# A two-layer recurrent kernel (RNN, then LSTM): the LSTM's input product placed in other steps, first layer two steps further ahead

**Trace summary.** One profiled execution on the slowest core, in us unless ns is written; L12 is line 12 of the kernel. 1 busy time (PEld: TensorE's weight loads), 2 busy tenths in 40 slices (PEclk: granted clock), 3 DMA queues, 4 the chain that ended last, 5 costly groups with the idle time before them and its releaser, 6 DMA issues.

```text
span 500.0 us, 86502 instructions
## 1 busy us (share of the span) xinstructions
PE 468.5 (94%) x39380; PEld 403.0 (81%) x39380; DVE 386.4 (77%) x3180; ACT 289.8 (58%) x1810; POOL 54.6 (11%) x261
## 2 busy tenths in 40 slices
PE   7489999999999999999999999999999999999997
PEld 3478888888788888888888888888888888888886
DVE  4248888878878888887887888788777888878776
ACT  3236666666556666666655666666665666566664
POOL 1001111111011111111101111101111111110100
PEclk9759999999999999999999999999999999999999
DMA  8200000000000000000000000000000000000000
GB/s 292 99 10 11 16 18 11 14 16 15 11 17 16 9 17 17 12 14 16 17 9 17 16 11 16 16 14 11 17 16 10 16 16 12 14 17 14 11 17 11
DMA packets 29324, 11.61 MB, mean 23 GB/s; under 512 B 28368, under 2 KB 28624, under 8 KB 28880
## 3 DMA queue, kind: packets, MB, share of 16 engines
q1 hardware_dynamic: 28824, 11.06, 8.3%
q10 hardware_dynamic: 440, 0.01, 0.1%
HBM read 6.86 MB, written 2.10 MB: 18 GB/s over the span
## 4 chain that ended last, share of the span: by engine, by line
PE 82%; DVE 8%; issue 4%; ACT 3%; DMA 3%; ACTq 0%; POOL 0%; SPq 0%; DVEq 0%
PE gate_acc L465 56%; PE rnn_acc L426 15%; PE x_acc L426 11%; ACT gates L248 3%; DVE terms L334 3%; DVE gate_acc L316 2%; DMA x_mm<-x 1%; DMA lstm_b<-lstm_b_dram 1%; DVE lstm_h L348 1%; DVE bank L339 1%; DVE rnn_turned L293 1%; ACT rnn_h L242 0%; ACT bank L257 0%; DVE gates L339 0%; POOL x L208 0%
## 5 line engine op out<-in xcount | busy, mean ns | idle before, releaser
L465 PEld LDWEIGHTS gate_acc<-lstm_h,lstm_wh 128*32 128x32 f32 x32768 | 310.9, 111 | 77.5 <-DVE lstm_h L348 65.6
L465 PE MATMUL gate_acc<-lstm_h,lstm_wh 128*32 128x8 f32 x32768 | 333.2, 179 | 23.7 <-DVE lstm_h L348 16.4
L334 DVE SCALAR_TENSOR_TENSOR terms<-gates 128x16 f32<-128x16 f32 x512 | 89.7, 175 | 77.7 <-ACT gates L248 71.3
L248 ACT ACTIVATE gates<-gate_acc 128x24 f32<-128x24 f32 x512 | 97.4, 190 | 65.7 <-PE gate_acc L465 12.8
L426 PE MATMUL rnn_acc<-rnn_wh,rnn_h 128*8 128x64 f32 (+3 forms) x4224 | 112.4, 224 | 3.2 <-ACT rnn_h L242 3.1
L239 ACT ACTIVATE rnn_h<-rnn_turned 128x16 f32<-128x16 f32 x256 | 55.3, 216 | 103.3 <-DVE rnn_turned L293 102.9
L316 DVE TENSOR_TENSOR gate_acc<-x_sums,lstm_b 128x48 f32<-128x48 f32 (+1 forms) x512 | 100.2, 196 | 2.4 <-ACT tanh_o L253 1.6
L208 POOL TENSOR_TENSOR x<-x_down,rnn_h 128x16 f32<-128x16 f32 x256 | 54.1, 221 | 428.1 <-DVE y_down L356 213.2
L339 DVE SCALAR_TENSOR_TENSOR bank<-terms 128x8 f32<-128x8 f32 x512 | 89.1, 174 | 8.9
L253 ACT ACTIVATE tanh_o<-gate_acc 128x8 f32<-128x8 f32 x512 | 89.5, 175 | 11.1 <-PE gate_acc L465 1.6
L257 ACT ACTIVATE bank<-bank 128x8 f32<-128x8 f32 x512 | 83.0, 162 | 17.1 <-DVE bank L339 1.7
(11 more groups left out here) (29 smaller groups left out, 31.6 us busy)
## 6 DMA issues: line engine op xcount, KB each, us to landing
x_mm<-x_dram SPq DMA_DIRECT2D x65, 32.0 KB, 1.7
x_mm<-x SPq DMA_DIRECT2D x64, 32.0 KB, 1.8
y_dram<-y_down SPq DMA_DIRECT2D x64, 32.0 KB, 1.5
x_down<-x_dram SPq DMA_DIRECT2D x1, 1888.0 KB, 7.8
lstm_wx<-lstm_wx_dram SPq DMA_DIRECT2D x1, 1024.0 KB, 6.4
lstm_wh<-lstm_wh_dram SPq DMA_DIRECT2D x1, 1024.0 KB, 8.3
rnn_wx<-rnn_wx_dram SPq DMA_DIRECT2D x1, 256.0 KB, 2.9
rnn_wh<-rnn_wh_dram SPq DMA_DIRECT2D x1, 256.0 KB, 3.1
```

The costliest lines, as they stand in the source:

```text
L248: nc.scalar.activation(gates[k][:, 0:IFG], gate_acc[:, IFG0 + k, 0:IFG * BATCH], TANH, scale=SUM_SCALE) \
L334: nc.vector.scalar_tensor_tensor(out=terms[k][:], in0=gates[k][:, 0:2], scalar=1.0, in1=gates[k][:, 2:4], op0=ALU.add, op1=ALU.mult).then_ ...
L465: last = nc.tensor.matmul(gate_acc[LANES * j:LANES * j + LANES, b, BATCH * i:BATCH * i + BATCH], lstm_wh[:, k, j, LANES * n:LANES * n + LA ...
```

**Timings so far.**

| what | value |
|---|---|
| median of 3 runs | 500.68 us (500.17 to 503.41) |
| profiled execution, its own time | 501.76 us |
| its span | 500.0 us |
| PE busy | 468.5 us (94%) |
| PEld busy | 403.0 us (81%) |
| DVE busy | 386.4 us (77%) |
| ACT busy | 289.8 us (58%) |
| POOL busy | 54.6 us (11%) |
| granted TensorE clock, 20 to 32 us | 0.50 |
| granted TensorE clock, 100 to 490 us | 1.00 |
| PE waiting for lstm_h of DVE, whole span | 16.4 us, 63 times |
| weight loads of x_acc waiting for the DMA into x1_mm, whole span | 1.0 us, 4 times |

**Task.**

```python
# layer 0: h = tanh(h @ Wh + x_t @ Wx + b), h0 = cond        (Wx, Wh 256 x 256)
x = x + rnn(x, cond)
# layer 1: z = x_t @ Wx + b + h @ Wh                          (Wx, Wh 256 x 1024)
#   i, f, o, g = split(z); c = sig(f) * c + sig(i) * tanh(g); h = sig(o) * tanh(c)
x = x + lstm(x, cond)
return x                                                      # 8 x 256 x 256, float32
```

**Patch.** The RNN layer runs 10 steps ahead (LEAD), with BIASED = 8 as the step from which its bias comes from a matmul. The halves of the LSTM's input product go to other places: k = 0 to step p = 3, behind the gate products and ahead of the RNN step and the loop's branch; the first four blocks of k = 1 behind the RNN step p = 0, the last four behind p = 1. The RNN's own input product moves from p = 0 to p = 2. x1 has three slots; GpSimd copies a group of it into x1_mm, where a DMA did. Ahead of the loop there are ten RNN steps, not eight, and the first half of one more input product.

```diff
-LEAD = 2 * PHASES
+X1_RING = 3
+LEAD = 2 * PHASES + 2
+BIASED = 2 * PHASES
+NEXT_GROUP = 3
+SPLIT_BLOCK = BLOCK_COUNT // 2
...
-            def load_x1_mm(g):
-                sp.wait_ge(x_acc_ready, g)
-                sp.wait_ge(x1_ready, min((g + 1) * PHASES, T))
-                sp.dma_start(x1_mm[:], x1[:, g % RING]).then_inc(x1_mm_loaded, 16)
...
+            def fill_x1_mm(g):
+                pool.wait_ge(x1_ready, min(g * PHASES + PHASES, T))
+                pool.wait_ge(x_acc_ready, g)
+                nc.gpsimd.tensor_copy(x1_mm[:], x1[:, g % X1_RING]).then_inc(x1_mm_ready, PHASES)
...
                 add_x1(s)
+                if s >= PHASES and s % PHASES == PHASES - 1:
+                    fill_x1_mm(s // PHASES)
...
-                if s == LEAD - 1:
+                if s == LEAD - 2:
                     turn_x_sums(0)
...
-                if t % PHASES == PHASES - 1 and t + 1 < T:
+                if t % PHASES == PHASES - 1:
                     turn_x_sums(t // PHASES + 1)
...
-            def lstm_input(stationary, k):
-                return turned(x_acc, stationary[:, k], lambda j: lstm_wx[:, k, j], start=k == 0)
+            def lstm_input(stationary, k, first=0, end=BLOCK_COUNT):
+                blocks = slice(LANES * first, LANES * end)
+                return turned(x_acc[:, blocks], stationary[:, k], lambda j: lstm_wx[:, k, j, blocks], start=k == 0)
...
                     lstm_step(n, p)
+                    if p == 2:
+                        pe.wait_ge(x_mm_loaded, first * (16 // PHASES) + (16 - 16 // PHASES))
+                    if p == PHASES - 1:
+                        pe.wait_ge(x_sums_ready, first + (2 * PHASES - 1))
+                        pe.wait_ge(x1_mm_ready, first + (2 * PHASES - 1))
+                        lstm_input(x1_mm[:], 0)
+                    rnn_step(n + (LEAD - 1), p + LEAD, x_mm[:] if p == 2 else None)
                     if p == 0:
-                        pe.wait_ge(x_mm_loaded, n * (16 // PHASES) + (16 - 16 // PHASES))
-                    rnn_step(n + (LEAD - 1), p + LEAD, x_mm[:] if p == 0 else None)
+                        lstm_input(x1_mm[:], 1, 0, SPLIT_BLOCK)
                     if p == 1:
-                        pe.wait_ge(x1_mm_loaded, first * (16 // PHASES) + (16 - 16 // PHASES))
-                        lstm_input(x1_mm[:], 0)
-                    if p == 2:
-                        lstm_input(x1_mm[:], 1).then_inc(x_acc_ready, 1)
+                        lstm_input(x1_mm[:], 1, SPLIT_BLOCK, BLOCK_COUNT).then_inc(x_acc_ready, 1)
...
             for s in range(LEAD):
-                if s == LEAD - 3:
+                if s == LEAD - 4:
                     pe.wait_ge(lstm_wx_scaled, len(GATE_RUNS) * HALVES)
                     pe.wait_ge(x1_ready, PHASES)
                     lstm_input(x1[:, 0], 0)
-                if s == LEAD - 2:
+                if s == LEAD - 3:
                     lstm_input(x1[:, 0], 1).then_inc(x_acc_ready, 1)
...
-                if s < LEAD - 4:
+                if s < PHASES:
                     keep_warm(spare_bank, 3)
...
+            pe.wait_ge(x_sums_ready, PHASES)
+            pe.wait_ge(x1_mm_ready, PHASES)
+            lstm_input(x1_mm[:], 0)
             pe.wait_ge(o_put, 1)
```

More of the change, by code:

```diff
@@ L66, in two_layer_program @@
         x1_mm = sbuf("x1_mm", [128, HALVES, LANES])
-        x1 = sbuf("x1", [128, RING, HALVES, LANES])
+        x1 = sbuf("x1", [128, X1_RING, HALVES, LANES])
         rnn_h = sbuf("rnn_h", [128, PHASES, HALVES, LANES])
@@ L102, in two_layer_program @@
         x_mm_loaded = sem("x_mm_loaded")
-        x1_mm_loaded = sem("x1_mm_loaded")
         slot_free = [sem(f"slot_free{r}") for r in range(RING)]
@@ L120, in two_layer_program @@
         x1_ready = sem("x1_ready")
+        x1_mm_ready = sem("x1_mm_ready")
         x_acc_ready = sem("x_acc_ready")
@@ L137, in two_layer_program @@
         y_ready = sem("y_ready")
-        FIRST_X, NEXT_X = 2, 3 + RING
+        FIRST_X, NEXT_X = NEXT_GROUP, 2 * NEXT_GROUP
         def cols(p):
@@ L145, in ring, with x1_ring @@
             return s // PHASES % RING
+        def x1_ring(s):
+            return s // PHASES % X1_RING
         block = ctx.enter_context(nc.Block())
@@ L156, in _ @@
             sp.dma_start(lstm_wh[:], lstm_wh_d).then_inc(lstm_wh_loaded, 16)
-            sp.dma_start(x_mm[:], x[:, RING]).then_inc(x_mm_loaded, 16)
+            sp.dma_start(x_mm[:], x[:, NEXT_GROUP]).then_inc(x_mm_loaded, 16)
             sp.wait_ge(parts_zeroed, 1)
@@ L182, in _ @@
                     store(g - 1)
-                load_x1_mm(g + 1)
-                load_x_mm(g + RING + 1)
+                load_x_mm(g + NEXT_GROUP + 1)
             store(GROUPS - 1)
@@ L188, in _ @@
                 sp.wait_ge(slot_free[r], 16 + 16 * GROUPS // RING)
-            sp.wait_ge(x1_mm_loaded, 16 * GROUPS)
             sp.wait_ge(x_mm_loaded, 16 * (GROUPS + 1))
@@ L197, in add_x1 @@
                 g, p = s // PHASES, s % PHASES
-                if p == 0 and g == RING:
+                if p == 0 and g == X1_RING:
                     pool.wait_ge(x_acc_ready, 1)
[L201 to L205, removed]
+                if g >= X1_RING:
+                    pool.wait_ge(y_ready, s - X1_RING * PHASES + 1)
                 pool.wait_ge(rnn_h_ready, s + 2)
-                nc.gpsimd.tensor_tensor(x1[:, ring(s), :, cols(p)], x_down[:, g, :, cols(p)],
+                nc.gpsimd.tensor_tensor(x1[:, x1_ring(s), :, cols(p)], x_down[:, g, :, cols(p)],
                                         rnn_h[:, (s + 1) % PHASES, :, cols(p + 1)], ALU.add).then_inc(x1_ready, 1)
+            def fill_x1_mm(g):
+                pool.wait_ge(x1_ready, min(g * PHASES + PHASES, T))
+                pool.wait_ge(x_acc_ready, g)
+                nc.gpsimd.tensor_copy(x1_mm[:], x1[:, g % X1_RING]).then_inc(x1_mm_ready, PHASES)
             pool.wait_ge(x_loaded, 16)
@@ L217, in _ @@
                 add_x1(s)
+                if s >= PHASES and s % PHASES == PHASES - 1:
+                    fill_x1_mm(s // PHASES)
+            for g in range(GROUPS, GROUPS + 2):
+                fill_x1_mm(g)
         @block.scalar
@@ L237, in rnn_tanh @@
                 z = rnn_z.rearrange("q (k c) -> q k c", c=LANES)[:, :, cols(p)]
-                if s >= LEAD:
+                if s >= BIASED:
                     nc.scalar.activation(rnn_h[:, (s + 1) % PHASES, :, cols(p + 1)], z, TANH).then_inc(rnn_h_ready, 1)
@@ L356, in make_y @@
                 nc.vector.scalar_tensor_tensor(out=y_down[:, r, :, cols(p)], in0=lstm_h[:, (t + 1) % RING], scalar=0.5,
-                                               in1=x1[:, r, :, cols(p)],
+                                               in1=x1[:, x1_ring(t), :, cols(p)],
                                                op0=ALU.mult, op1=ALU.add).then_inc(y_ready, 1)
@@ L448, in rnn_step @@
                         pe.wait_ge(rnn_z_turned, s_reg)
-                    if s >= LEAD:
+                    if s >= BIASED:
                         rnn_bias()
-                    rnn_input(group_x, start=s < LEAD)
+                    rnn_input(group_x, start=s < BIASED)
                 pe.wait_ge(rnn_h_ready, s_reg + 1)
@@ L534, in _ @@
                     pe.wait_ge(rnn_wh_loaded, 16)
-                rnn_step(s, s, x_down[:, 1] if s == PHASES else None)
-                if s < LEAD - 4:
+                if s == BIASED:
+                    pe.wait_ge(ones_ready, 1 + SPLITS)
+                    pe.wait_ge(b_parts_ready, 16 * SPLITS)
+                rnn_step(s, s, x_down[:, s // PHASES] if s > 0 and s % PHASES == 0 else None)
+                if s < PHASES:
                     keep_warm(spare_bank, 3)
-            pe.wait_ge(ones_ready, 1 + SPLITS)
-            pe.wait_ge(b_parts_ready, 16 * SPLITS)
+            pe.wait_ge(x_sums_ready, PHASES)
+            pe.wait_ge(x1_mm_ready, PHASES)
+            lstm_input(x1_mm[:], 0)
             pe.wait_ge(o_put, 1)
```

**Outcome.** The kernel now needs 2.3% more time.

The changed kernel takes 512.72 us (median of 4 runs, 512.54 to 515.29) where the kernel before takes 502.05 us: a ratio of 1.0232 with a 95% interval of 1.0182 to 1.0282. It is about 10.7 us slower.

The account below looks back on a forecast made before the run. The LSTM's recurrence was taken to bound the loop, about 7.29 us a group. From 500.7 us, plus 2.5 (prologue) and 0.2 (end), less 2.0 (small gains), came 501.4, called 501.5 us, range 497 to 507.

Parts of the forecast that it names:

- The step that failed: Loop, step p = 3: gets the full half input product of 0.45 us and comes to 1.82 us, as p = 2 was.
- the end of the DMA: Loop: the waits for the DMA into x1_mm, 1.0 us, are among the small things the change can give back.
- The chain through ScalarE and VectorE: Loop: the chain is as long in both steps and keeps its length; four steps stay about 7.29 us a group.
- Lightening TensorE in p = 0 and p = 1: Loop, steps p = 0 and p = 1: they get lighter by half a piece and gain nothing.
- The longer prologue: Ahead of the loop: two added RNN steps and the extra half product, a net loss of 2.5 us.
- The rival that was named: Step p = 3, no slack: branch cost emerges, 0.1 us in 64 turns, about 508 us; slower by over 1% given 0.22.

**Why the prediction was wrong.**

The forecast was no change, 501.5 us within 497 to 507; the kernel came to 512.72 us, 1.0232 of the kernel before.

**The main cause.** The half of the LSTM's input product that was moved into step p = 3 starts with a matmul that waits for two semaphores (the transposed sums and the copied operand), and such a matmul starts about 0.11 us late: the gate products ahead of it take 1.25 us to the next piece of TensorE's work, not 1.14. Step p = 3 had no room for that. It took 1.90 us, where the recurrence needs 1.82, and step p = 0 behind it took 1.86. With one of the two waits put on a gate product in the middle of the step, and work, order and branch left as they were, the two steps took 1.82 and 1.83 us and the kernel 1.0096 of the kernel before, in place of 1.0232. Both semaphores had long been set: the transposition ended at 248.42 us and the copy at 247.07, and the matmul started at 248.79. So it was not the data that came late. What happens in the engine in these 0.11 us is not shown.

**The step that failed.** The prediction added up step p = 3 as 1.14 + 0.23 + 0.45 = 1.82 us, from a step in which the half product stood behind the RNN step and none of the first matmuls waited for more than one semaphore. The term mis-sized was the first: 1.25, not 1.14, and the total 1.90. The trace of the kernel before had it already. In its step p = 0 the gate products were followed by the RNN's bias product, whose first matmul waits for two semaphores (the loaded x and the turned sums of the RNN), and the timeline of TensorE showed 1.24 us:

```profile
254.31 1.28 PE L465 MATMUL gate_acc<-lstm_h,lstm_wh 128*32 128x8 f32 x128 [0.25 <-DVE lstm_h L348]
255.55 0.21 PE L426 MATMUL rnn_acc<-b_parts,ones 128*32 128x64 bf16 x4
...
256.13 1.28 PE L465 MATMUL gate_acc<-lstm_h,lstm_wh 128*32 128x8 f32 x128
```

That step still fitted into 1.82 us, so that the cost was hidden there. On how such waits are carried, the Trainium skill (Perfetto Trace Analysis, Identifying Dependency Chains) says that "instructions waiting on multiple engines may have EventSemaphore instructions inserted prior to the instruction with additional wait conditions". The traces fit that as far as they go: they show the late start, 1.24 and 1.25 us with two waits against 1.11 to 1.15 with one. No row of them shows such an instruction, so that it is not shown to be the reason.

**The copy on GpSimd.** The prediction counted the end of the DMA as a gain of 1.0 us and gave the copy no price. It has one: it runs beside VectorE's cell update in step p = 2, which is on the recurrence, and the update takes 0.22 us in place of 0.17 there. In 58 of the 59 copies between 50 and 490 us the update started 0.03 to 0.06 us behind the start of the copy and ended 0.02 or 0.03 us behind its end; in the one left it started with the copy and took 0.17 us. With the copy made by ScalarE in its idle time the step fell from 1.86 to 1.82 us and the kernel to 1.0158; with the two waits parted as well, the same move took it from 1.0096 to 1.0016. The Trainium skill (GPSIMD Engine Reference, Specifications) names contention of GpSimd with VectorE instructions that have two SBUF inputs, as this update has; the measured lengthening agrees. The Trainium skill (SBUF — State Buffer, SBUF: two separate sides) also says that whichever of two such instructions starts first has the shared ports for its whole length and that the other is blocked. The trace agrees in that the update ends right behind the copy; but it ends less than its own 0.17 us behind, so that the measured price is 0.05 us and not the 0.20 us that were left of the copy.

**What held.** The chain through ScalarE and VectorE is about 1.82 us in every step in which no copy runs beside it. Lightening TensorE in p = 0 and p = 1 gained next to nothing: with both costs taken away a group took 7.324 us against 7.346 before, a gain of 1.4 us over the loop where up to 2 were forecast. Some 0.6 us of it is the last group, which before waited for the DMA into x1_mm and took 7.89 us. The longer prologue costs 2.2 to 3.0 us by the traces of the four runs in which the clock stayed at 1.00 until behind 18 us; 2.5 were forecast.

**The rival that was named.** A branch with no slack ahead of it was put at 0.1 us a turn and 508 us. It is not that: with the half product still ahead of the branch and one wait taken off it, the weight loads behind the branch did not wait for h, so that there was no slack, and still steps p = 3 and p = 0 took 1.82 and 1.83 us. Where the half product kept its two waits and TensorE came late, in the changed kernel and in the one with ScalarE's copy, p = 0 lost 0.04 us behind the branch (its gate products took 1.18 us to the next piece). That this is the branch is only argued; it went to 0.01 us with the second wait.

**The sum.** The loop lost 0.130 x 62 = 8.0 us, the prologue 2.2 to 3.0 and the end 0.3: 10.5 to 11.3 us, and 10.7 were measured. Taken singly, the second wait costs 0.106 us a group and the copy 0.044, together 0.150, and 0.02 of that is hidden by what the change gains. Without both, the kernel is at 1.0016 (0.9997 to 1.0034) of the kernel before.

**What to carry to other kernels.**

Where work is moved into a slack of its own size, count what its first instruction waits for: a matmul with a second semaphore cost 0.11 us here though both were set, and putting the second wait on an earlier matmul that waits for nothing took that away. Before evening out an engine's load, look whether the dependent chain is as long in the steps that are light already; if it is, there is nothing to win and only the slack to lose. Work for GpSimd was not free here where it ran beside an operation of VectorE on the critical chain; ScalarE, which idled at that moment, was the better place.

**What the runs showed that was not expected.**

- A first matmul with two waits followed the gate products after 1.24 us (before, p = 0) and 1.25 us (after, p = 2 and p = 3); with one wait after 1.11 to 1.15 us, but for the 1.18 us of p = 0 behind the branch where p = 3 ended late.
- A GpSimd copy of 128x64 float32 (0.24 us) lengthened a VectorE operation of 128x8 from 0.17 to 0.22 us, once a group: 2.6 us over the kernel. The operation started a little behind the copy and ended 0.02 or 0.03 us behind its end, 58 times of 59.
- Ahead of the loop the granted clock fell to 0.50 (1.2 GHz) at 11 us in one execution of the changed kernel, after two microseconds in which TensorE had been busy for 0.07 and 0.41 us, and only behind 18 us in executions of three other kernels with the same prologue work on TensorE (the waits parted; the copy by ScalarE; both); that execution was 2.6 us above the median of its kernel.
